# A graph kernel's first attention layer in two parts: late edges' scores beside the scatter of early messages

**Trace summary.** One profiled execution on the slowest core, in us unless ns is written; L12 is line 12 of the kernel. 1 busy time (PEld: TensorE's weight loads), 2 busy tenths in 40 slices (PEclk: granted clock), 3 DMA queues, 4 the chain that ended last, 5 costly groups with the idle time before them and its releaser, 6 DMA issues. The chain is left out here.

```text
span 10111.2 us, 174363 instructions
## 1 busy us (share of the span) xinstructions
PE 7204.9 (71%) x38263; PEld 5887.5 (58%) x38264; DVE 6678.0 (66%) x13643; ACT 3039.9 (30%) x9998; POOL 6620.5 (65%) x6493
## 2 busy tenths in 40 slices
PE   4954544538887677775667888868887788868877
PEld 3954444437776555553445555556666666656665
DVE  6865555554444699997666777766666666676666
ACT  2620000011111100003664545544433333434343
POOL 0058888857777177774554777627776677757776
PEclk7976666655555899998996767679999889989999
DMA  4345555553232377775652333324444444444444
GB/s 134 74 88 97 98 98 97 97 120 81 81 81 77 80 247 246 246 247 163 175 172 76 98 95 96 93 79 155 154 156 138 147 153 155 151 127 159 155 154 146
DMA packets 773358, 1335.81 MB, mean 132 GB/s; under 512 B 159700, under 2 KB 498048, under 8 KB 732448
## 3 DMA queue, kind: packets, MB, share of 16 engines
q1 hardware_dynamic: 476080, 880.56, 26.9%
q0 software_dynamic: 297072, 453.23, 20.3%
HBM read 1063.69 MB, written 270.46 MB: 132 GB/s over the span
## 5 line engine op out<-in xcount | busy, mean ns | idle before, releaser
L2016 POOL DMA_INDIRECT T<-gather_d,srci x1260 | 1227.0, 974 | 678.9 <-issue 382.2
L2016 POOL DMA_INDIRECT LG<-gather_d,srci x1248 | 1225.2, 982 | 380.3 <-issue 378.5
L905 POOL DMA_INDIRECT added_d<-T,slots x832 | 1291.0, 1552 | 266.1 <-issue 194.0
L1211 POOL DMA_INDIRECT T<-wide_d,srci x832 | 853.4, 1026 | 461.9 <-issue 244.3
L973 DVE TENSOR_TENSOR T<-T,PS 128x129 f32 (+1 forms) x2930 | 756.5, 285 | 543.2 <-PE PS L2072 484.9
L998 POOL DMA_INDIRECT T<-gather_d,srci x832 | 804.0, 966 | 348.1 <-issue 253.3
L825 PE MATMUL PS<-T 128*128 128x128 f32 x1664 | 422.6, 434 | 759.6 <-DVE T L864 759.6
L2145 DVE TENSOR_TENSOR_SCAN T<-T,PS 128x512 f32<-128x512 f32 x624 | 796.3, 1276 | 147.8 <-issue 104.4
L1619 POOL DMA_INDIRECT T<-gather_d,srci x624 | 627.3, 1005 | 348.1 <-issue 169.5
L825 PEld LDWEIGHTS PS<-T 128*128 128x128 f32 x1664 | 361.6, 320 | 816.5 <-DVE T L864 816.5
L2059 PE MATMUL PS<-T 128*128 128x128 f32 x5016 | 764.0, 300 | 92.2 <-DVE T L2152 91.9
(11 more groups left out here) (325 smaller groups left out, 16552.9 us busy)
## 6 DMA issues: line engine op xcount, KB each, us to landing
T<-quads_d SPq DMA_DIRECT2D x315, 1024.0 KB
T<-edge_rows_d SPq DMA_DIRECT2D x210, 512.0 KB
edge_rows_d<-T SPq DMA_DIRECT2D x208, 512.0 KB, 2.9
onehot_t_d<-T SPq DMA_DIRECT2D x208, 256.0 KB, 3.4
T<-onehot_t_d SPq DMA_DIRECT2D x208, 256.0 KB
H<-onehot_t_d SPq DMA_DIRECT2D x208, 256.0 KB
T<-gather_d,srci POOLq DMA_INDIRECT x2716, 2.6
T<-in_ea SPq DMA_DIRECT2D x832, 36.0 KB
```

What stands on the lines that cost most here:

```text
L905: gp.indirect_dma_start(added_d[u][:, :], bass.IndirectOffsetOnAxis(ap=slots[:, k:k + 1], axis=0), part(OUT[r], u), None, compute_op=ALU.a ...
L1211: gp.indirect_dma_start(part(R[n % deep], u, width), None, table[:, :], bass.IndirectOffsetOnAxis(ap=srci[:, k:k + 1], axis=0)).then_inc(r ...
L2016: gp.indirect_dma_start(part(R[n % DEEP], u), None, gather_d[:, :], bass.IndirectOffsetOnAxis(ap=srci[:, k:k + 1], axis=0)).then_inc(rows_ ...
```

**Old kernel.**

| what | value |
| --- | --- |
| time, median of 3 runs | 10114.02 us (10112.77 to 10123.48) |
| the profiled execution's own time | 10112.94 us |
| span of the profile | 10111.2 us |
| busy share of the span: PE, PEld, DVE, ACT, POOL | 71%, 58%, 66%, 30%, 65% |
| granted TensorE clock, mean | 0.797 of full speed |
| POOL's scatter into `added_d` (L905) | 832 instructions, 1291.0 us busy, 1552 ns each |

**Computes.**

```
h = relu(layernorm(x));  h = h @ W + b                       # 6250 x 128
row, col = src, dst
e   = leaky_relu(h[row] @ a_src + h[col] @ a_dst + a_b)      # one score for each edge
att = softmax(e, axis=0)                                     # over ALL edges at once
out = segment_sum(att * h[col], row, num_segments=6250)
x   = x + out
```

**Modification.** The groups are split at group 72 (`EARLY`). The scores of the first 72 groups are made as before, in a stage of their own, and weights are made from them with their own maximum, without division by the sum. Then the messages of these 72 groups are scattered, into four further copies (`early_d`); beside it, in the same blocks of the engines, the scores of the other 136 groups are made, two score groups to each message group, from the fifth message group on. Then a second softmax stage finds the common maximum and the sum over all edges, the weights of the late groups, and one factor `ratio` for everything early. Last the messages of the 136 late groups are scattered into `added_d`; beside it the early copies are read back and added to `X`, times `ratio`. All eight copies are set to zero in the first stage, from `H` instead of from a part of `T1`. The score buffers move to `T1`, and the late scores have two PSUM places instead of four.

```diff
+EARLY = 72
+        early_d = [dram(f"early_{k}_d", [ROWS + P, DIM]) for k in range(COPIES)]
...
-            edge_weights()
-            softmax_over_edges()
-            add_messages([(0, P, I["L1_W1a"][0:DIM, :]), (DIM, P, bias_row(I["L1_b1a"])),
-                          (2 * DIM, EDGE_DIM, I["L1_W1a"][DIM:DIM + EDGE_DIM, :])])
+            edge_stages([(0, P, I["L1_W1a"][0:DIM, :]), (DIM, P, bias_row(I["L1_b1a"])),
+                         (2 * DIM, EDGE_DIM, I["L1_W1a"][DIM:DIM + EDGE_DIM, :])])
...
+            first = Scores(0, EARLY // span, 0, RING)
+            second = Scores(EARLY, (GROUPS - EARLY) // span, 2048, 2)
+            early = Messages(0, trips_a, early_d, early_in)
+            late = Messages(EARLY, (GROUPS - EARLY) // RING, added_d, scattered)
...
+                def vector(self, dve, j, e, last):
+                    n = j * span + e
+                    if not (last and e >= span - 2):
+                        self.hots(dve, n + 2, j + (e + 2) // span, (e + 2) % span)
+                    if not (last and e == span - 1):
+                        self.pick(dve, n + 1, (e + 1) % 2)
+                    self.mask(dve, n, e)
...
+                @block.tensor                       # beside the scatter of the early messages
+                    def trip(j, scores=True):
+                        for r in range(RING):
...
+                            if scores:
+                                bs = numbers_at(pe, brow, (j - 1) * (span * GROUP) + (2 * r * GROUP + EARLY * GROUP + LEAD), 2 * GROUP, BLOCKS)
+                                second.products(pe, j - 1, 2 * r, bs[0:GROUP])
+                            early.rows(pe, j * RING + r, r, own[r % 2 * GROUP:r % 2 * GROUP + GROUP])
+                            if scores:
+                                second.products(pe, j - 1, 2 * r + 1, bs[GROUP:2 * GROUP])
+                            early.sums(pe, j * RING + r, r % 2)
...
+                @block.vector
+                    def trip(j, last=False):
+                        for r in range(RING):
+                            early.prepare(dve, c, j, r, False)
+                            second.vector(dve, j - 1, 2 * r, last)
+                            early.weigh(dve, j, r)
+                            second.vector(dve, j - 1, 2 * r + 1, last)
...
+                @block.scalar
+                    def trip(j, last=False):
+                        for r in range(RING):
+                            second.scalar(act, j - 1, 2 * r, last)
+                            second.scalar(act, j - 1, 2 * r + 1, last)
+                            early.out(act, j, r, False)
...
+                    V.tensor_scalar(less_max, max_b, max_a, -1.0, ALU.max, ALU.mult).then_inc(vv_done.h, 1)
+                    V.scalar_tensor_tensor(sums_b, sums_a, ratio, sums_b, ALU.mult, ALU.add).then_inc(vv_done.h, 1)
+                    V.tensor_tensor(ratio, ratio, total, ALU.mult)
...
+                        x = X[:, bass.ds(at, cols)]                       # beside the scatter of the late messages
+                        V.scalar_tensor_tensor(x, back_rows[r][:, 0:cols], ratio, x, ALU.mult, ALU.add).then_inc(folded.h, 1)
```

More of the change, by code:

```diff
@@ L207, in build @@
         scattered = [sig(f"scattered_{k}") for k in range(COPIES)]
+        early_in = [sig(f"early_in_{k}") for k in range(COPIES)]
+        score_hots, folded = sig("score_hots"), sig("folded")
+        fetched = ring_of("fetched")
         copies_read = [sig(f"copies_read_{j}") for j in range(BLOCKS // NB)]
@@ L587, in _ @@
                     gp.wait_ge(vv_done.h, vv_done.at(1))
-                    for k in range(COPIES):
-                        gp.dma_start(added_d[k].rearrange("(t p) f -> p t f", p=P),
-                                     zeros.rearrange("p (t f) -> p t f", f=DIM)).then_inc(scattered[k].h, 16)
+                    zero_copies(gp, early_d, early_in)
+                    zero_copies(gp, added_d, scattered)
                 @block.sync
                 def _(sp):
[L594 to L597, removed]
                     for h in range(RING):
-                        steps(h, h)
-                    with sp.Fori(0, trips - 1) as j:
+                        first.load(sp, h, h)
+                    with sp.Fori(0, first.trips - 1) as j:
                         for h in range(RING):
-                            sp.wait_ge(hots_made.h, hots_made.done(j * span + (2 * h + 1)))
-                            steps(j * RING + (RING + h), h)
+                            first.load_next(sp, j, h)
                 @block.tensor
@@ L608, in _ @@
                     scored.lead(pe)
-                    with pe.Fori(0, trips) as j:
+                    with pe.Fori(0, first.trips) as j:
                         for e in range(span):
-                            n, r = j * span + e, e % RING
                             if e % 2 == 0:
                                 bs = numbers_at(pe, brow, j * (span * GROUP) + (e * GROUP + LEAD), 2 * GROUP, BLOCKS)
[L614 to L619, removed]
+                            first.products(pe, j, e, bs[e % 2 * GROUP:e % 2 * GROUP + GROUP])
                 @block.vector
@@ L623, in _ @@
                     c = vch.on(dve)
-                    V.memset(zeros, 0.0).then_inc(vv_done.h, 1)
+                    V.memset(H[:, :], 0.0).then_inc(vv_done.h, 1)
                     for i in range(2):
-                        V.memset(EQ[i], 1.0)
+                        V.memset(EQW[i], 1.0)
                     c.link(V.tensor_single_scalar(quotients, srci[:, :], 7, ALU.arith_shift_right))
                     c.link(V.tensor_copy(hic, quotients))
-                    for s in (hots_made, masked, end_hots):
+                    for s in (score_hots, masked, end_hots):
@@ L630, in _ @@
                         s.lead(dve)
[L632 to L650, removed]
-                        for e in range(span):
[L652 to L664, removed]
+                    first.vector_first(dve)
+                    with dve.Fori(0, first.trips - 1) as j:
+                        for e in range(span):
+                            first.vector(dve, j, e, False)
+                    for e in range(span):
+                        first.vector(dve, first.trips - 1, e, True)
@@ L669, in _ @@
                         s.lead(act)
[L671 to L680, removed]
@@ L682, in _ @@
-                    total(0, 0)
-                    with act.Fori(0, trips - 1) as j:
+                    first.totals(act, 0, 0)
+                    with act.Fori(0, first.trips - 1) as j:
                         for e in range(span):
-                            total(j * span + (e + 1), (e + 1) % 2)
-                            take(j * span + e, e % 2)
+                            first.scalar(act, j, e, False)
                     for e in range(span):
[L688 to L695, removed]
-            vv_done.passed(1)
-        def softmax_over_edges():
-            w, t = LG[:, 0:STEPS], T2[:, 0:STEPS]
-            mx, ax, sm, asm_ = (small[:, k:k + 1] for k in range(4))
+                        first.scalar(act, first.trips - 1, e, True)
+            first.passed()
+            vv_done.passed(1)
@@ new lines, in scores_masked @@
+            def scores_masked(c, w, d, t):
+                c.link(V.tensor_scalar(t, d, 0.0, None, ALU.is_ge))
+                c.link(V.scalar_tensor_tensor(t, d, float(P), t, ALU.is_lt, ALU.mult))
+                c.link(V.scalar_tensor_tensor(w, w, 0.01, w, ALU.mult, ALU.max))
+                c.link(V.tensor_tensor(w, w, t, ALU.mult))
+                c.link(V.tensor_scalar(t, t, BIG, -BIG, ALU.mult, ALU.add))
+                c.link(V.tensor_tensor(w, w, t, ALU.add))
+            border = EARLY * GROUP + LEAD
@@ L702, in softmax_over_edges @@
+            w_a, w_b = w[:, 0:border], w[:, border:STEPS]
             with nc.Block() as block:
@@ L705, in _ @@
                     c = vch.on(dve)
[L706 to L710, removed]
-                    c.link(V.tensor_scalar(t, t, BIG, -BIG, ALU.mult, ALU.add))
-                    c.link(V.tensor_tensor(w, w, t, ALU.add))
-                    V.tensor_reduce(mx, w, AX.X, ALU.max).then_inc(vv_done.h, 1)
+                    scores_masked(c, w_a, dloc[:, 0:border], T2[:, 0:border])
+                    V.tensor_reduce(less_b, w_a, AX.X, ALU.max).then_inc(vv_done.h, 1)
                     dve.wait_ge(gch_done.h, gch_done.at(1))
-                    V.tensor_scalar(ax, ax, -1.0, None, ALU.mult).then_inc(vv_done.h, 1)
-                    dve.wait_ge(gch_done.h, gch_done.at(2))
-                    c.link(V.reciprocal(asm_, asm_))
-                    c.link(V.tensor_scalar(w, w, asm_, None, ALU.mult))
+                    V.tensor_scalar(less_max, max_a, -1.0, None, ALU.mult).then_inc(vv_done.h, 1)
                 @block.gpsimd
@@ L723, in _ @@
                     gp.wait_ge(vv_done.h, vv_done.at(1))
```

(198 more changed lines are left out.)

343 lines of the change are left out of this document (176 added, 167 removed).

**Forecast.** It took VectorE, not GpSimd, to bound the 68 shared groups at about 8.4 us each. Removed scores -242, second passage +28 and shared groups +68 sum to -146 us: 9970 us predicted, between 9915 and 10060.

**Effect.** The edit saved 1.6% of the run time.

The changed kernel takes 9954.26 us (median of 4 runs, 9949.83 to 9961.86) where the kernel before takes 10114.26 us: 160 us less, a ratio of 0.9841 with a 95% interval of 0.9824 to 0.9858. The profiled execution of after is the slowest of its four, with a span of 9960.1 us.

The account below looks back on a forecast made before the run.

Parts of the forecast that it names:

- the shared period: In the 68 groups with early scatter beside late scores, VectorE sets about 8.4 us a group, giving back 68 us.
- Removed work: In the score stage, bound by TensorE, 136 groups at 1.78 us each leave the path, saving 242 us.
- Second passage: An added passage from scores to scatter, taken at 28 us from the earlier 24 us, with one reduction more.
- The clock: Shared groups: clock stays low, period 11.5 us, 279 us given back, kernel about 10180 us; chance of slower 0.06.
- The fold: In the late scatter, adding back the early copies fits into VectorE's idle time, with no time added to the sum.

**Why the prediction was right in its size and wrong on who sets the shared period.**

**The cause of the gain, 160 us.** The late 136 groups' scores left the path and went beside the scatter of the early messages. The first scatter began 237.5 us sooner (345.8 instead of 583.3 us), and only 36 us of that came back as slower early scatters, 27 as a second softmax passage and 4 beside the fold. With the split kept but the late scores moved back into a stage of their own, the kernel took 10178.34 us, 224 us more than with the overlap and some 69 more than the kernel before. So splitting costs, and hiding the scores pays.

**Removed work: right.** The prediction priced 136 groups at 1.78 us of TensorE, 242 us, from the score stage's full occupation. Measured: 237.5.

**Second passage: right.** 28 us were taken from the one passage in the trace of before, plus a margin for one more reduction across partitions. Measured: 26.7.

**The shared period: the step that failed.** For the 68 groups in which early messages and late scores run side by side, the prediction added up VectorE's work, 6.9 us a group, then 0.9 for byte compares slowed beside scatters and 0.6 for waits, and let VectorE set 8.4 us, so that 68 us were to come back. The period was 7.93, and 35.8 us came back. VectorE did not set it: it was busy 6.5 us and waited 1.3 us a group for scatters to land, while GpSimd idled only the 0.30 us between scatters. The compares were not slowed (493 to 500 ns), and VectorE's weighing waited for TensorE 1.8 us in all. The mis-sized term hid a wrong mechanism that pointed the same way: the two engines do delay each other, but here the scatter was the one delayed, from 1.55 to 1.69 us. A scatter that begins within a VectorE `tensor_tensor` with two SBUF inputs ends 1.41 to 1.44 us after that instruction, so it grows by what is left of it beyond 0.13 us; that is 24.4 of the 34.8 us by which the 251 scatters begun between 380 and 880 us were too long, and those that began within a byte compare, or had one begin late in them, account for the rest. Two runs bear it out. With one more 0.68 us VectorE instruction in each group the kernel became 22 us faster (9931.97 us), not 47 slower. With the pick of the scores reading one of its inputs from PSUM, the scatter fell to 1.56 us, the period to 7.41 and the time to 9925.28, while the compares rose to 588 and 736 ns; that edit also moved scatters off another two-input instruction, the product with the triangle, and off the byte compares, so the operand's own share of the gain is not known.

The Trainium skill, in SBUF — State Buffer, section "Who interferes with whom", says that a VectorE instruction with two SBUF inputs contends with a GpSimd instruction that reads SBUF, that the fast forms of `tensor_scalar` contend too, that one with at most one SBUF input outside those forms does not, and that the order of issue decides who waits. The trace agrees where the VectorE instruction came first: 79 of 79 scatters that began within the pick (the compare by which VectorE builds its masks for the late scores, 128x256, two SBUF inputs) were long, 1.73 us on average, 34 of 44 that began within a byte compare were, none of 4 that began within an instruction with a PSUM input was, and none of 82 in the kernel with one more VectorE instruction. Where the scatter came first it differs for the two-input instructions: wherever in a scatter they began, the pick took at most 0.43 us, and VectorE's two other two-input products and compares of 128x512 took at most 0.70, which are their usual times; there the measurement decides. Byte compares did wait: 140 that began 0.45 to 0.60 us into a scatter of the kernel before took 0.74 us on average.

**The clock: the feared case did not come.** The prediction's slow case had TensorE at the lower of its two levels (1.2 GHz) with 10.7 us of matmuls a group. In the shared stretch TensorE was busy 79% of the time and the granted clock was 0.93; in the scatter stage of the kernel before it was busy 50%, at 0.61.

**What the sum left out.** The fold beside the late scatter was taken as free. The late scatters took 4 us longer beside it (1012.4 against 1008.2), and no run parts the fold from other causes. Behind the first layer, in code that is the same, the profile of after is 19 us longer than that of before (7907.6 against 7888.7 us), and the other three profiles with the split 10 to 14 us longer (7898.9 to 7903.1). So the 170 us saved in the first layer are 151 between the two profiles; between the medians they are 160, as the profiled execution of after is the slowest of its four. Whether the split causes the 19 us, or one profile of before happened to be short, stays open: that kernel's own runs spread over 29 us (10094.52 to 10123.48), and no run isolated it.

**Luck.** The time for the shared groups was 32 us too dear in the sum. By the profiles 4.5 us less were saved than forecast, and 4 us beside the fold and 19 behind the layer were not in the sum. These nearly cancel the 32, so that the total came out close is in part luck.

**What to carry to other kernels.**

Work may be put beside a stage that another engine bounds as long as the host engine keeps some waiting time: price it by what is then bound, not by the sum of the busy engine's work. When GpSimd issues indirect DMAs all through a stage, look at which VectorE instructions with two SBUF inputs run where its instructions start, and how much of them is left there. Moving one operand to PSUM, with the shift in phase that came with it, was worth 29 us here, and an added instruction that shifted the phase 22 us. Read the mean duration of the bounding instruction again after the change: its count and its gaps were as before, and the loss lay in its length.

**What the runs showed of the hardware that was not expected.**

- The indirect scatter with addition (128 rows of 512 bytes) occupies GpSimd 1.55 us by itself. When it begins within a `tensor_tensor` of VectorE with two SBUF inputs, it ends 1.41 to 1.44 us after that instruction (all 495 scatters with more than 0.14 us of it left, in five profiles); when less is left, it keeps its length (610 scatters, at most 1.57 us). The delay is not symmetric: a pick that began at 640.87 us, inside a scatter that ran from 640.33 to 641.98 us in the kernel with one more VectorE instruction, took its usual 0.42 us.
- The byte compare (128x512, uint8 to float32) takes 0.49 us alone. In the kernel before, 140 that began 0.45 to 0.60 us into a scatter took 0.74 us on average and 57 that began 0.60 to 0.75 us into one 0.64. A scatter can also be the one delayed: in the changed kernel 34 of the 44 that began within a byte compare took over 1.62 us.
- In the changed kernel VectorE waited 1.3 us a group for scatters to land, and the two engines kept a fixed phase: 39 of the 40 scatters that began within VectorE's product with the triangle did so 0.36 us after its start. Adding 0.68 us of work to each group moved them to a better phase.
